# Rebuilding the preparation stage of an adaptive-norm attention and expert block: shared between VectorE and ScalarE, with its intermediate tensors laid out by pairs

### Which function is being tuned?

```python
x = L0_attn_hidden_states                       # (4, 1024, 128) float32
mod = (_silu(L0_c) @ L0_wmod).reshape(4, 6, 1, -1)
sa, ca, ga, sb, cb, gb = (mod[:, k] for k in range(6))
ga = (2 * (ga >= 0) - 1) * jnp.maximum(jnp.abs(ga), 0.25)      # gb alike
h = _layernorm(x) * (1 + ca) + sa
# attention: 16 heads of width 8, rotary on the first two of each
qkv = h @ Wqkv.T + bqkv
probs = softmax(q @ k.T * 8 ** -0.5 + causal_mask)
L = jnp.eye(s) - jnp.tril(probs, -1)
A = solve_triangular(L, diagonal(probs)[..., None] * v, lower=True)
x = x + ga * (A @ Wd.T + bd)
h = _layernorm(x) * (1 + cb) + sb
# a gated dense layer, plus 8 experts of 2048 chosen by product keys in each of 4 heads
x = x + gb * ffn(h)
```

### What does the change do?

Normalising moves from VectorE to ScalarE (one scaled and shifted activation for each 128 rows), and the multiply by 1 + ca and the addition of sa move behind the turn, into the ScalarE copy out of PSUM, where they are one value per partition (modc). The expert layer does the same with cb and sb. Only ga and gb stay in mod. The bf16 copies of the high and middle parts move to ScalarE, and the diagonal-logit copies take another place in its order. The weights are turned behind the first batch's turn and projection, in banks of their own, and wnat and dT lie in the space of kall, so that stage and the store of dT no longer stand in the way of the batches. The part stores go out one by one as they are ready; keys are stored once for each part, and a pair of batches lies side by side. Keys are loaded in three column ranges: the first block as before, the second after the xb loads of steps 0 and 1, the rest after those of steps 2 and 3. The maxima of the second step (s_ == 1) begin six slots later.

```diff
-        qs_d = dram("qs_d", [B, 2, KR, G2, S], BF16)
-        ks_d = dram("ks_d", [B, 2, KR, G2, S], BF16)
+        qs_d = dram("qs_d", [2, 2, 6, HD, 2, G2, S], BF16)
+        ks_d = dram("ks_d", [2, 2, 3, HD, 2, G2, S], BF16)
         ed_d = dram("ed_d", [4, P, G2, 2, P], F32)
         dT_d = dram("dT_d", [P, NCH, D], F32)
...
-        mod = sb("mod", [P, B, 6, D])
+        mod = sb("mod", [P, B, 2, D])
+        modc = sb("modc", [P, 4, B])
...
+        early = ExitStack()
+        wnat = sb("wnat", [P, 24 + NCH, D], at=early)
+        dT = sb("dT", [P, NCH, D], at=early)
+        early.close()
         kall = sb("kall", [P, B, G2, S], BF16, at=att)
...
-        stage = sb("stage", [P, 5, S], at=prep)
-        wnat = stage[:, :, :].rearrange("p f (t d) -> p (f t) d", d=D)
+        stage = sb("stage", [P, 7, S], at=prep)
...
         t1, t2, qf, kf, prod = (stage[:, k, :] for k in range(5))
-        over = ExitStack()
-        dT = sb("dT", [P, NCH, D], at=over)
-        over.close()
+        rests = (stage[:, 5, :], stage[:, 6, :])
...
+        def own_keys(b):
+
+            return (b + 2) % B
...
         EXTRA = 10
+        HEAD = 12
...
                     n_of = first[s_] - first[s_ - 1]
-                    jobs_at[2 * first[s_ - 1] + k * 2 * n_of // len(mine)].append(len(jobs))
+                    head = HEAD if s_ == 1 else 0
+                    jobs_at[2 * first[s_ - 1] + head + k * (2 * n_of - head) // len(mine)].append(len(jobs))
                 jobs.append(job)
...
-        ka_ld = ("ka_ld0", "ka_ld1")
+        ka_ld, kb_ld, kc_ld = ("ka_ld0", "ka_ld1"), ("kb_ld0", "kb_ld1"), ("kc_ld0", "kc_ld1")
+        RUNS = ((0, 3), (3, 2), (5, 1))
...
-            for hh in range(2):
-                sp.dma_start(kall[64 * hh + KR:64 * hh + HALF, :, :, :].rearrange("p b g n -> p (b g) n"),
-                             onesk[:, :].unsqueeze(1).broadcast_to([HALF - KR, B * G2, S])).then_inc(s["k1_ld"], 16)
-
-            sp.wait_ge(s["wt_sb"], (24 + NCH) // 4)
-            sp.dma_start(dT_d, dT[:, :, :]).then_inc(s["dT_st"], 16)
+
+            def ones_of_keys(bs):
+                for hh in range(2):
+                    sp.dma_start(kall[64 * hh + KR:64 * hh + HALF, bs, :, :].rearrange("p b g n -> p (b g) n"),
+                                 onesk[:, :].unsqueeze(1).broadcast_to([HALF - KR, (bs.stop - bs.start) * G2, S])).then_inc(s["k1_ld"], 16)
+            ones_of_keys(slice(2, 4))
 
             def load_qa(s_):
                 i = block_of(s_)
-                for bb in range(2):
-                    for hh in range(2):
-                        sp.dma_start(qa[64 * hh:64 * hh + KR, s_ % 2, bb, :, :], qs_d[batch(s_, bb), hh, :, :, i * P:(i + 1) * P]).then_inc(s[q_ld[s_ % 2]], 16)
+                for hh in range(2):
+                    sp.dma_start(qa[64 * hh:64 * hh + KR, s_ % 2, :, :, :].rearrange("p b g n -> p (b g) n"),
+                                 qs_d[s_ % 2, hh, :, :, :, :, i * P:(i + 1) * P].rearrange("r d b g n -> (r d) (b g) n")).then_inc(s[q_ld[s_ % 2]], 16)
+
+            def load_keys(pr, cols, sems):
+                at = own_keys(batch(pr, 0))
+                for hh in range(2):
+                    for r, count in RUNS:
+                        sp.dma_start(kall[64 * hh + r * HD:64 * hh + (r + count) * HD, at:at + 2, :, cols].rearrange("p b g n -> p (b g) n"),
+                                     ks_d[pr, hh, 0:count, :, :, :, cols].rearrange("r d b g n -> (r d) (b g) n")).then_inc(s[sems[pr]], 16)
+
+            def store_part(u, part):
+                b, qk = u // 2, u % 2
+                sp.wait_ge(s[("hi_ready", "mid_ready", "parts")[part]], u + 1)
+                r, count = RUNS[part]
+                for hh in range(2):
+                    own = qkp[64 * hh:64 * hh + 64, qk, part, :]
+                    if qk == 0:
+                        for k in range(r, r + count):
+                            sp.dma_start(qs_d[b // 2, hh, k, :, b % 2, :, :], own).then_inc(s[parts_st[0][b // 2]], 16)
+                    else:
+                        sp.dma_start(ks_d[b // 2, hh, part, :, b % 2, :, :], own).then_inc(s[parts_st[1][b // 2]], 16)
 
             def load_pair(pr):
                 sp.wait_ge(s[parts_st[0][pr]], 16 * 24)
                 load_qa(pr)
-                sp.wait_ge(s[parts_st[1][pr]], 16 * 24)
-                for bb in range(2):
-                    b = batch(pr, bb)
-                    for hh in range(2):
-                        sp.dma_start(kall[64 * hh:64 * hh + KR, b, :, 0:P], ks_d[b, hh, :, :, 0:P]).then_inc(s[ka_ld[pr]], 16)
-            for b in range(B):
-                for qk, dst, order in ((0, qs_d, (0, 0, 1, 1, 0, 2)), (1, ks_d, (0, 1, 0, 1, 2, 0))):
-                    sp.wait_ge(s["parts"], 2 * b + qk + 1)
-                    for hh in range(2):
-                        for r, part in enumerate(order):
-                            sp.dma_start(dst[b, hh, r * HD:(r + 1) * HD, :, :].rearrange("d g s -> (d g) s"),
-                                         qkp[64 * hh:64 * hh + 64, qk, part, :]).then_inc(s[parts_st[qk][b // 2]], 16)
-                    if (b, qk) == (2, 0):
-                        sp.wait_ge(s["c_ready"], 5)
-                        load_pair(0)
+                sp.wait_ge(s[parts_st[1][pr]], 16 * 12)
+                load_keys(pr, slice(0, P), ka_ld)
+            for u in range(2 * B):
+                store_part(u, 0)
+                if u:
+                    store_part(u - 1, 1)
+                    store_part(u - 1, 2)
+                if u == 2:
+                    sp.wait_ge(s["wt_sb"], (24 + NCH) // 4)
+                    sp.dma_start(dT_d, dT[:, :, :]).then_inc(s["dT_st"], 16)
+                    ones_of_keys(slice(0, 1))
+                if u == 4:
+                    sp.wait_ge(s["dT_st"], 16)
+                    ones_of_keys(slice(1, 2))
+                if u == 5:
+                    sp.wait_ge(s["c_ready"], 5)
+                    load_pair(0)
+            store_part(2 * B - 1, 1)
+            store_part(2 * B - 1, 2)
             load_pair(1)
-            for b in range(B):
-                for hh in range(2):
-                    sp.dma_start(kall[64 * hh:64 * hh + KR, b, :, P:S], ks_d[b, hh, :, :, P:S]).then_inc(s["kb_ld"], 16)
...
+                if s_ < 2:
+                    load_keys(s_, slice(P, 2 * P), kb_ld)
+                elif s_ < 4:
+                    load_keys(s_ - 2, slice(2 * P, S), kc_ld)
...
+            def normalise(b):
+                a.wait_ge(s["shift_ready"], b + 1)
+                if b:
+
+                    a.wait_ge(s["hT_ps"], b)
+                for t in range(NI):
+                    last = nc.scalar.activation(hn[:, t, :], xin[:, b, t, :], ACT.Identity, bias=shift[:, t:t + 1], scale=rs[:, t:t + 1])
+                last.then_inc(s["h_ready"], 1)
+
             def turned(b):
                 a.wait_ge(s["hT_ps"], b + 1)
-                nc.scalar.activation(hT[:, :], pb[0][:, :], ACT.Copy).then_inc(s["hT_sb"], 1)
+                if b == 0:
+                    a.wait_ge(s["modc_sb"], 1)
+                nc.scalar.activation(hT[:, :], pb[0][:, :], ACT.Identity, bias=modc[:, 0, b:b + 1], scale=modc[:, 1, b:b + 1]).then_inc(s["hT_sb"], 1)
+
+            def high_part(u):
+                b, qk = u // 2, u % 2
+                a.wait_ge(s["res_ready"], u + 1)
+                if b:
+
+                    a.wait_ge(s[parts_st[qk][(b - 1) // 2]], 16 * (12, 6)[qk] * (1 + (b - 1) % 2))
+                nc.scalar.activation(qkp[:, qk, 0, :], (qf, kf)[qk], ACT.Copy).then_inc(s["hi_ready"], 1)
+
+            def middle_part(u):
+                a.wait_ge(s["rest_ready"], u + 1)
+                nc.scalar.activation(qkp[:, u % 2, 1, :], rests[u % 2], ACT.Copy).then_inc(s["mid_ready"], 1)
 
...
             weights_turned(0)
-            for b in range(B):
-                a.wait_ge(s["mod_ps"], b + 1)
-                nc.scalar.activation(mod[:, b, :, :].rearrange("p m d -> p (m d)"), pb[b][:, 0:768], ACT.Copy).then_inc(s["mod_sb"], 1)
+            a.wait_ge(s["mod_ps"], 1)
+            nc.scalar.activation(mod[:, :, :, :].rearrange("p b m d -> p (b m d)"), pb[1][:, :], ACT.Copy).then_inc(s["mod_sb"], 1)
             deviations(0)
-            a.wait_ge(s["w_in"], 16 * setup_in["w_in"])
-            for n in range(1, (24 + NCH) // 4):
+            normalise(0)
+            turned(0)
+            for n in range(1, 6):
+                weights_turned(n)
+            high_part(0)
+            for n in range(6, (24 + NCH) // 4):
                 weights_turned(n)
             a.wait_ge(s["c_ready"], 5)
-            turned(0)
             for b in range(B):
+                if b:
+                    high_part(2 * b)
+                    middle_part(2 * b - 1)
+                    diagonal_logits(b - 1)
+                values(b)
                 if b + 1 < B:
                     deviations(b + 1)
-                values(b)
+                middle_part(2 * b)
```

(202 more changed lines are left out.)

24 lines of the change are left out of this document (8 added, 16 removed).

### Where does the old version spend its time?

How to read it: one execution, slowest core, us unless ns; L and a number is a source line. 1 busy time by engine, 2 the same in 40 slices (tenths; PEclk the granted TensorE clock), 3 DMA queues, 4 the chain that set the end, 5 groups by cost and what they waited for, 6 DMA issues and landing times.

```text
span 1947.5 us, 50215 instructions
## 1 busy us (share of the span) xinstructions
PE 1488.8 (76%) x22048; PEld 993.3 (51%) x22048; DVE 1503.8 (77%) x3595; ACT 626.8 (32%) x938; POOL 136.8 (7%) x137
## 2 busy tenths in 40 slices
PE   6665388878868777888987975778887797878776
PEld 4343155555545544554543543555656474646546
DVE  4982688878687687779688455789898989888896
ACT  2002133332443444444454462323131313232230
POOL 1000111111110110110101011000000000000000
PEclk9776667675887777677687695789899898989898
DMA  8469523220232022022021122000000000000000
GB/s 196 97 149 166 118 64 64 64 64 10 65 64 56 32 42 56 32 42 56 11 56 50 9 56 87 2 1 6 2 6 2 6 2 6 1 6 7 1 6 7
DMA packets 131422, 86.15 MB, mean 44 GB/s; under 512 B 100738, under 2 KB 118276, under 8 KB 126724
## 3 DMA queue, kind: packets, MB, share of 16 engines
q1 hardware_dynamic: 131204, 82.95, 19.2%
HBM read 31.54 MB, written 49.28 MB: 42 GB/s over the span
## 4 chain that ended last, share of the span: by engine, by line
DVE 44%; PE 41%; ACT 6%; issue 5%; POOL 1%; DMA 1%; SPq 1%; DVEq 0%; POOLq 0%; ACTq 0%
DVE mraw L1279 11%; DVE tb L1320 7%; DVE zb L1325 6%; PE pb L1047 5%; PE pb L960 4%; PE pb L939 4%; DVE iv L1379 3%; PE pb L1061 3%; PE pb L972 3%; PE pb L1072 3%; DVE sv L1372 3%; PE pb L902 3%; PE pb L885 2%; DVE r L1455 2%; DVE su L1466 2%
## 5 line engine op out<-in xcount | busy, mean ns | idle before, releaser
L1279 DVE TENSOR_REDUCE mraw<-pb 128x2 f32<-128x1024 f32 (+3 forms) x304 | 350.4, 1163 | 155.1 <-PE pb L890 113.9
L636 ACT ACTIVATE et<-pb 128x1024 f32<-128x1024 f32 x224 | 229.4, 1024 | 157.7 <-PE pb L902 156.7
L1320 DVE TENSOR_TENSOR tb<-cst,zb 128x31 f32<-128x31 f32 (+15 forms) x496 | 193.0, 389 | 72.3 <-POOL cst L553 59.7
L885 PE MATMUL pb<-kall,qa 64*128 64x512 bf16 (+3 forms) x768 | 142.6, 409 | 72.7 <-DVE mraw L1279 71.9
L1325 DVE TENSOR_TENSOR zb<-zb,tb 128x31 f32<-128x31 f32 (+15 forms) x496 | 181.6, 366 | 13.5
L939 PE MATMUL pb<-et,a_all 128*9 128x128 f32 x3584 | 178.0, 328 | 0.8 <-ACT rts L649 0.4
L1061 PE MATMUL pb<-r,hoty 128*128 128x64 bf16 x3072 | 122.8, 207 | 72.3 <-DVE r L1455 58.6
L902 PE MATMUL pb<-qm,kall 64*128 64x128 bf16 x2304 | 136.3, 249 | 38.5 <-ACT ed L636 18.0
L1061 PEld LDWEIGHTS pb<-r,hoty 128*128 128x128 bf16 x3072 | 116.9, 107 | 83.5 <-DVE r L1455 60.7
L1047 PE MATMUL pb<-h2T,down_s 128*128 128x512 f32 x256 | 131.9, 669 | 33.4 <-ACT su L720 33.4
L902 PEld LDWEIGHTS pb<-qm,kall 64*128 64x128 bf16 x2304 | 81.2, 106 | 101.4 <-issue 36.4
(11 more groups left out here) (193 smaller groups left out, 2195.4 us busy)
## 6 DMA issues: line engine op xcount, KB each, us to landing
ed_d<-ed SPq DMA_DIRECT2D x32, 1024.0 KB, 4.6
cst<-ed_d SPq DMA_DIRECT2D x128, 64.0 KB, 4.8
qs_d<-qkp SPq DMA_DIRECT2D x48, 128.0 KB, 2.4
ks_d<-qkp SPq DMA_DIRECT2D x48, 128.0 KB, 2.4
qa<-qs_d SPq DMA_DIRECT2D x64, 96.0 KB, 2.6
kall<-ks_d SPq DMA_DIRECT2D x8, 672.0 KB, 21.8
xin<-L_attn_hidden_states SPq DMA_DIRECT2D x4, 512.0 KB, 9.4
kall<-onesk SPq DMA_DIRECT2D x2, 1024.0 KB, 18.1
```

The source lines that it names most:

```text
L636: nc.scalar.activation(dst, src, ACT.Exp, scale=SCALE).then_inc(s["exp_done"], 1)
L885: last = mm(place, qa[64 * hh:64 * hh + HALF, par, bb, g0 + m, :], kall[64 * hh:64 * hh + HALF, batch(s_, bb), g0 + m, c0:c0 + w], start=m ...
L1279: V.reduce_max(mraw[:, bb, :, g0:g0 + count, c0 // 512], unit_bank(k)[:, :].rearrange("p (e n) -> p e n", e=2)[:, :, 0:count * w].rearrang ...
L1320: V.tensor_tensor(tb[:, 0:u, 0:w], xb[:, par, j:j + 1, u:].broadcast_to([P, u, w]), zb[:, par, 0:u, j:j + 1].broadcast_to([P, u, w]), ALU. ...
```

### How fast was the old version?

| | us |
|---|---|
| median of three runs (lowest, highest) | 1949.51 (1944.8, 1950.9) |
| profiled execution, its span | 1949.32, 1947.5 |
| PE busy, DVE busy, ACT busy (share of the span) | 1488.8 (76%), 1503.8 (77%), 626.8 (32%) |
| in the first 300 us, DVE's normalising: L1187, L1189, L1190 | 8.6, 4.9, 4.9 |
| in the first 300 us, DVE's copies into bf16: L1254, L1256 | 5.5, 5.5 |
| in the first 300 us, PE's turns L809, bias rows L830, diagonal logits L841 | 7.9, 8.8, 10.7 |
| issue to landing: kall<-ks_d of 672 KB, ed_d<-ed, cst<-ed_d | 21.8, 4.6, 4.8 |
| the two multiply-adds with mod in the expert layer, L1358 and L1359, mean of one | 0.693, 0.692 |

### What was predicted before the run?

The prediction took TensorE to become the preparation's limit after VectorE is relieved, and key loads to cause the stall behind step 0. Gains of 19 + 19, or 38 us, gave 1911 us, between 1886 and 1932.

### What happened to the run time?

Faster: a run takes 1.5% less time than it did.

The changed kernel takes 1915.78 us (median of four runs, 1911.32 to 1923.73), the kernel before 1947.15 us beside it. The ratio is 0.9845, 95% interval 0.9811 to 0.9879: about 31 us or 1.6% faster. The profiled spans are 1947.5 and 1915.3 us, 32.2 us apart.

The account below looks back on a forecast made before the run.

Parts of the forecast that it names:

- The preparation: Head of the span, before the attention steps: four batches end near 131 us, some 19 us earlier.
- the batch loop: Four batches of the preparation: start near 43 us after inputs, first projection, weights and their copies; 22 us each.
- one hand-over exposed: Within each batch of the preparation: one exposed hand-over from VectorE through ScalarE, included in the 22 us.
- The stall: Behind step 0, VectorE waits for GpSimd and its xb loads: 29.14 us shrink to about 10, so 19 us go.
- an unhindered store and load of ed_d: Behind step 0: store and load of 4.6 and 4.8 us still leave about 10 us of stall.
- the later maxima of step 1: In the attention: delaying these maxima moves work and removes none.
- The collision: Small key loads collide with xb loads of steps 1 to 3, each waiting 20 us more: 60 us lost, about 1972 us.
- The expert layer, forecast at nothing: Expert layer: VectorE loses 1.4 us per block, ScalarE's copy becomes four instructions, TensorE mostly on the chain; nothing counted.
- 19 + 19: Whole kernel: 19 us from earlier preparation plus 19 us from the stall behind step 0, 38 us together.

### Why was the prediction right, and where its steps were off?

**Main cause.** The kernel is 31 us faster because its preparation is shorter and because step 0 of the attention no longer waits behind key loads that it does not need. Two things carry it: the preparation ends 23.6 us earlier (125.6 against 149.2 us), and VectorE's and GpSimd's wait of about 29 us for the xb loads of step 0 is gone, because the key loads no longer stand ahead of them in SyncE's one queue. With the key loads alone put back ahead of step 0 the kernel took 1.0035 of the time before (1.0007 to 1.0064): the first scaling of xb moved from 161.7 to 219.5 us, though the preparation still ended at 125.6 us. So in the changed layout the faster preparation brings nothing without the order of the loads. Part of that is the layout itself: with the same column range and packets as before, but each load cut into runs of 24, 16 and 8 partitions, the keys put back in front took 58 us to move, against 36 us before. The order alone in the old kernel was not run. Steps 1 to 7 then give 13.5 us back, and the expert layer changes nothing.

**The preparation, forecast to end 19 us earlier, ended 23.6 us earlier.** The forecast let the batch loop begin near 43 us (the turned weights were in at 39.7, and VectorE's first rotary product had started at 31.6) and take 22 us a batch (24, by VectorE's rotary products at 79.8 and 103.8 us). The forecast had TensorE become the limit with one hand-over exposed. That step missed: TensorE was busy 18.2 of 24 us from 80 to 104 us, and the chain of waits from 61.8 to 122.3 us goes through the part stores (59% of it SyncE's issuing, 30% landings) and not through TensorE. In that batch ScalarE's copy of the high part waited 10.1 us for query stores of the last batch to land, its normalising came late for that, and TensorE waited 4.3 us for it. TensorE is close behind, though: with the key stores issued by GpSimd, a third of SyncE's part stores, a batch still took 24 us and the preparation ended only 3.5 us earlier. The batch was undersized and the start was set too late; the errors partly cancel. With the wait for the store of dT put back, and ScalarE's first bf16 copy behind all turned weights, the batches started 16.4 us later and the preparation ended 7.1 us later (132.7 us). No run takes the shared-out work back, so its part of the other 16.5 us is argued and not shown.

**The stall, forecast to shrink from 29 to about 10 us, vanished.** This term was mis-sized: the forecast left an unhindered store and load of ed_d. They still take their time, but TensorE fills it with step 0's row sums and step 1's scores, so xb was landing when GpSimd came to it. Between step 0's reciprocal and the first scaling of xb lie 1.0 us (160.7 and 161.7), 30.2 before (177.5 and 207.7). On the other hand step 0 itself became 6.7 us longer, which the forecast did not count: VectorE now idles there for 22.1 us in one piece (137.4 to 159.5; before, 18 us in several), waiting for TensorE, whose row sums run at the lower of its two clock levels (granted 0.50 of full speed, 1.2 GHz, from 149 to 159 us, 32 sums in 1.90 us; before, at 0.91, in 1.06 us). The forecast also said that the later maxima of step 1 move work and remove none. With them put back to their former slots, step 0 took 31.7 us instead of 35.1 (28.3 before), but then 7.8 us of stall were left, near the forecast's 10: the delay trades part of the stall for a longer step 0, and brings the first scaling 4.3 us forward. Net of the longer step 0 the forecast of 19 us was met by 22.4 (46.0 less 23.6).

**The collision, named as the way to a slower end and left out of the sum, happened in part, by another road.** The forecast had the key loads delay the xb loads of steps 1 to 3 by 20 us each. GpSimd waits for no xb load there; what the key loads held up was TensorE. In the trace the lead falls from 46.0 us at the first scaling to 32.5 us at step 7. Most of it, 7.9 us, goes between the inverses of step 1 and step 3, where TensorE stands still: 2.1 us at 251.6 and 7.7 us at 300.0 us, and each stop ended 1.4 to 1.6 us after a 16384-byte packet of code had landed late among key loads. With the keys loaded one column block at a time, no such pause is left in steps 1 to 3, the lead falls by 4.0 us instead of 13.5 up to step 7, and the kernel took 0.9746 of the time before (0.97 to 0.9792) instead of 0.9845 (0.9811 to 0.9879); its last output block came 8.7 us earlier. The Trainium skill, "Runtime: NRT & Kernel Launch", section "Instruction fetch mechanics", says that an engine's code is refilled in 16 KiB blocks through a DMA queue of its own; the 16384-byte packets of the instruction queue agree. The Trainium skill, "DMA: Bandwidth & Descriptors", section "Queues, rings and completion order", says that each DMA engine takes turns between its queues by whole packets of many descriptors; a code packet that comes late while the engines are 83% busy with keys fits that, but no run here shows the turns themselves. The other 5.6 of the 13.5 us, 3.6 of them lost at step 6, were not traced to a cause.

**The expert layer, forecast at nothing, gave nothing:** the lead is 32.9 us at its first output block and 32.4 at its last. VectorE's two passes of 0.69 us per block ended no wait there.

**The sum.** 19 + 19 gave 1911 us; measured 1915.78. By the milestones the terms came out as 23.6 + 22.4 - 13.5, or 32.5 us (the profiled spans are 32.2 us apart): both gains were a little larger than forecast, and the loss that the sum left out took them back and more. The forecast was right because its two main terms were the right ones; that it came within 5 us is luck in part, as errors of opposite sign cancelled within the preparation and in the sum.

### What carries over to other kernels?

Read the issuing queue, not only the landings: what stands ahead of an urgent transfer in one in-order queue can cost nearly its own time (key loads of 36 us made a stall of 29 us before), and loads wanted two steps later belong behind it. Then spread those loads thinly: a burst that no instruction waits for went here with stops of an engine that ended after a late packet of code; a pause inside a run of alike instructions with no semaphore behind it, next to a code packet that landed late, is the sign. A faster preparation is worth only what the next wait lets through, so undo the parts one at a time before crediting any.

### What did the runs show of the hardware that I had not expected?

- TensorE stopped for 7.7 us with no semaphore to wait for, while key loads held 83% of the DMA engines, and went on 1.6 us after a 16384-byte code packet had landed. Four kernels with the bursts of key loads behind steps 2 and 3 have two such stops each, of 2.1 to 7.7 us; three without them have none in these steps.
- Issuing can block for long: with eight key loads of 672 KB outstanding, SyncE needed 17.08 us to issue four loads of 96 KB; in the changed kernel two of 192 KB went out in 1.27 us.
- Packets of 1792 bytes took 242 ns in loads cut into runs of 24, 16 and 8 partitions, and 190 ns in loads of 48 partitions; the layout in device memory differed too.
- With the scores of step 1 taken out of TensorE's slots in step 0, its granted clock was 0.50 (1.2 GHz) from 149 to 159 us and 32 row sums took 1.90 us; with them put back it was 0.93 from 150.7 to 160.7 us, for the most part the upper level of 2.4 GHz, and the sums took about 1.07 us.
